# A fused transformer block: one probability plane converted by GpSimd's DMA, and two passes of the first query tile's scores as one matmul

**Trace summary.** One profiled execution on the slowest core, in us unless ns is written; L12 is line 12 of the kernel. 1 busy time (PEld: TensorE's weight loads), 2 busy tenths in 40 slices (PEclk: granted clock), 3 DMA queues, 4 the chain that ended last, 5 costly groups with the idle time before them and its releaser, 6 DMA issues.

```text
span 1561.9 us, 25669 instructions
## 1 busy us (share of the span) xinstructions
PE 1525.5 (98%) x8368; PEld 1327.2 (85%) x8368; DVE 1316.7 (84%) x2818; ACT 1130.4 (72%) x2516; POOL 962.7 (62%) x1208
## 2 busy tenths in 40 slices
PE   7999999999999999999999999999999999999996
PEld 6878888888888888888888888888888877888885
DVE  6888888888888888888888888888888877888877
ACT  5777777778777877777777777777777865555552
POOL 2767666766676667666766676667666744544453
PEclk9999999999999999999999999999999999999999
DMA  9445555556454545465546545554657541111100
GB/s 291 85 84 88 89 115 89 99 87 120 95 89 89 115 88 92 85 118 89 100 83 124 91 88 103 100 89 89 127 90 135 99 122 41 42 54 41 41 15 27
DMA packets 458629, 144.81 MB, mean 93 GB/s; under 512 B 435456, under 2 KB 449792, under 8 KB 458496
## 3 DMA queue, kind: packets, MB, share of 16 engines
q1 hardware_dynamic: 458496, 143.18, 47.1%
HBM read 25.70 MB, written 8.39 MB: 22 GB/s over the span
## 4 chain that ended last, share of the span: by engine, by line
PE 54%; DVE 20%; ACT 15%; issue 6%; DMA 3%; POOL 1%; SPq 0%; DVEq 0%; ACTq 0%
PE ring L791 25%; PE ring L865 8%; PE ring L1413 8%; PE out_ps L879 6%; ACT probs L512 5%; DVE probs L700 4%; PE out_ps L1437 4%; DVE pT_lo L687 4%; ACT half_hi L476 3%; DVE kT_lo L673 2%; ACT kT_hi L458 2%; DMA turned_hi<-half_hi 2%; ACT zT_hi L458 2%; DVE probs L706 1%; DVE v_lo L673 1%
## 5 line engine op out<-in xcount | busy, mean ns | idle before, releaser
L421 POOL TENSOR_TENSOR half_lo<-probs,half_hi 128x512 f16<-128x512 f32 (+3 forms) x512 | 508.0, 1022 | 18.3 <-DMA turned_lo<-half_lo 15.6
L415 POOL TENSOR_SCALAR probs<-probs,row_inv 128x512 f32<-128x512 f32 (+3 forms) x512 | 265.0, 537 | 404.8 <-DVE row_inv L709 404.8
L512 ACT ACTIVATE probs<-probs,neg_max 128x512 f32<-128x512 f32 (+3 forms) x512 | 284.7, 556 | 270.6 <-DVE neg_max L706 270.0
L706 DVE CUSTOM_DVE_ANT_0 probs<-probs,key_rel 128x512 f32<-128x512 f32 (+3 forms) x512 | 263.5, 533 | 56.6 <-DVE probs L700 2.0
L700 DVE TENSOR_SCALAR probs<-ring 128x512 f32<-128x512 f32 (+1 forms) x384 | 227.3, 592 | 2.9 <-POOL half_lo L421 2.2
L476 ACT CAST half_hi<-probs 128x512 f16<-128x512 f32 (+3 forms) x512 | 207.8, 458 | 3.5 <-DMA turned_hi<-half_hi 2.9
L482 ACT ACTIVATE pT_hi<-turned_hi 128x1664 fp32r<-128x1664 f16 x128 | 204.4, 1597 | 0.0
L1069 POOL TENSOR_TENSOR kept_lo<-hid,kept_hi 128x512 fp32r<-128x512 f32 x62 | 103.4, 1694 | 146.2 <-ACT kept_hi L1133 146.2
L687 DVE TENSOR_SCALAR pT_lo<-turned_lo 128x1664 fp32r<-128x1664 f16 x128 | 177.9, 1390 | 1.6 <-DMA turned_lo<-half_lo 1.4
L791 PE MATMUL ring<-kT_hi,qT_hi 128*128 128x512 f32 (+3 forms) x512 | 167.7, 328 | 7.0 <-DVE kT_lo L673 6.9
L865 PE MATMUL ring<-pT_lo,v_hi 128*128 128x512 f32 (+3 forms) x512 | 165.5, 323 | 0.0
(11 more groups left out here) (164 smaller groups left out, 4055.0 us busy)
## 6 DMA issues: line engine op xcount, KB each, us to landing
xin<-x SPq DMA_DIRECT2D x8, 512.0 KB, 4.7
attn_T<-out_T SPq DMA_DIRECT2D x7, 512.0 KB, 3.9
x<-x SPq DMA_DIRECT2D x7, 512.0 KB, 4.0
attn_in<-attn_T SPq DMA_DIRECT2D x7, 512.0 KB, 4.9
out<-y_out SPq DMA_DIRECT2D x7, 512.0 KB, 3.0
wq_raw<-wqT SPq DMA_DIRECT2D x4, 512.0 KB, 10.1
wk_raw<-wkT SPq DMA_DIRECT2D x4, 512.0 KB, 10.5
wv_raw<-wvT SPq DMA_DIRECT2D x4, 512.0 KB, 10.7
```

Of the source, the lines that this page charges most:

```text
L415: pool.tensor_scalar(blk, blk, row_inv[:, n:n + 1], PROB_SCALE, ALU.mult, ALU.mult).then_inc(probs_ready, 1)
L421: pool.tensor_tensor(half[1][:, cols], probs[:, AREA[i]:AREA[i] + WIDTH[i]], half[0][:, cols], ALU.subtract).then_inc(half_lo_ready, 1)
L512: act.activation(blk, blk, ACT.Exp, bias=neg_max[:, i:i + 1], scale=-1.0, accum_out=row_sum[:, n:n + 1]).then_inc(exp_done, 1)
L706: dve.tensor_tensor_reduce(blk, blk, key_rel[:, S - WIDTH[i]:S], -SLOPE[h], 3e38, ALU.add, ALU.min, neg_max[:, i:i + 1]).then_inc(max_read ...
```

**Old kernel.**

| what | value |
|---|---|
| median of three runs | 1565.69 us (1564.74 to 1567.13) |
| profiled execution, its time | 1563.69 us |
| its span, mean granted TensorE clock | 1561.9 us, 0.996 |
| TensorE busy | 1525.5 us, 98% |
| VectorE busy | 1316.7 us, 84% |
| ScalarE busy | 1130.4 us, 72% |
| GpSimd busy | 962.7 us, 62% |
| DMA queues, share of 16 engines | 47.1% |

**Reference program.**

```python
# x: 8 x 512 x 256; 16 heads of 128; all float32
h = layernorm(x) * (1 + ca) + sa
q, k, v = h @ Wq.T, h @ Wk.T, h @ Wv.T              # per head: 512 x 128
scores = clip(q @ k.T / sqrt(128), -1024, 1024)
scores = scores + slope[head] * key_position        # keys after the query: -inf
z = softmax(scores) @ v
x = x + ga * (z @ Wo)
h = layernorm(x) * (1 + cb) + sb
hid = silu(h @ w_gate) * (h @ w_up)                 # 1024 wide
x = x + gb * (keep_2_largest_of_4(hid) @ w_down)
```

**Modification.** The transposed high plane is converted from float16 to float32r by a DMA that GpSimd issues, whose rows are moved in 13 pieces of 128; the low plane is converted by ScalarE in place of VectorE. The factor 1/PROB_SCALE moves from the planes to the copies of z. The high and low part of k lie side by side, so that for the first query tile two passes (high q with high k, high q with low k) are one matmul of 2x128 columns into separate places of the bank; ScalarE copies the second result to SBUF and VectorE adds it to the first. The first tile shares a bank with the second tile now, not with the third. Loads of x and stores of the attention are cut into tiles, and VectorE's split of later weight chunks into halves.

```diff
-BANKS = [[3], [2, 0], [1]]
-BANK_COLS = [(0, 512), (512, 1024), (1024, 1280)]
+BANKS = [[3], [2], [0, 1]]
+BANK_COLS = [(0, 512), (512, 896), (896, 1280)]
+NARROW = slice(0, P)
+NARROW_REST = slice(384, 384 + P)
...
+    kT_both = at("kT_hi", [P, 2, S], F32R)
+    kT = [kT_both[:, s, :] for s in range(2)]
...
+    SLOW_START = 3
...
+        def cast_hi(heads):
+            if heads >= BEHIND:
+                pool.wait_ge(ring_filled, USE["z", heads - BEHIND] + 1)
+            pool.wait_ge(turned_hi_landed, 16 * heads)
+            pool.dma_start(pT[0][:, :, :], turned[0][:, :, :]).then_inc(pT_hi_ready, 16)
...
         def slot(g):                          # GpSimd
+            if g > SLOW_START:
+                cast_hi(g)
             for n, i in enumerate(BLOCK_ORDER):
...
-        def pT_hi(heads):                     # ScalarE
-            act.wait_ge(turned_hi_landed, 16 * heads)
-            act.activation(pT[0][:, :, :], turned[0][:, :, :], ACT.Copy,
-                           scale=1.0 / PROB_SCALE).then_inc(pT_hi_ready, 1)
+        def pT_lo(heads):
+            act.wait_ge(turned_lo_landed, 16 * heads)
+            act.copy(pT[1][:, :, :], turned[1][:, :, :]).then_inc(pT_lo_ready, 1)
...
+            if g > 0:                         # ScalarE, slot
+                act.wait_ge(half_lo_ready, g * TT)
+            act.wait_ge(ring_filled, USE["s", g, 2] + 1)
+            act.copy(probs[:, AREA[0]:AREA[0] + P], ring[USE["s", g, 2] % RING][:, NARROW_REST]).then_inc(narrow_copied, 1)
             for n, i in enumerate(BLOCK_ORDER):
...
-        def pT_lo(heads):                     # VectorE
-            dve.wait_ge(turned_lo_landed, 16 * heads)
-            dve.tensor_scalar(pT[1][:, :, :], turned[1][:, :, :], 1.0 / PROB_SCALE, None,
-                              ALU.mult).then_inc(pT_lo_ready, 1)
...
+                if n == 2:                    # VectorE, slot
+                    blk = probs[:, start:start + P]
+                    dve.wait_ge(narrow_copied, g + 1)
+                    dve.tensor_scalar(probs[:, start + P:end], bank[:, P:end - start], limit, -limit, ALU.min, ALU.max)
+                    dve.tensor_tensor(blk, bank[:, NARROW], blk, ALU.add).then_inc(ring_freed, 1)
+                    dve.wait_ge(ring_freed, USE[use] + 1)
+                    dve.tensor_scalar(blk, blk, limit, -limit, ALU.min, ALU.max).then_inc(narrow_steps, 1)
+                    wait_alone(dve, narrow_steps, g + 1)
...
+                    if i == 0:                # TensorE, scores
+                        both = bank[:, :].rearrange("p (a n) -> p a n", n=P)[:, 0:4:3, :]
+                        pe.matmul(both, qT[0][:, rows], kT_both[:, :, 0:P], start=True, stop=False)
+                        mm = pe.matmul(bank[:, NARROW], qT[1][:, rows], kT[0][:, 0:P], start=False, stop=True)
+                        continue
```

More of the change, by code:

```diff
@@ L53 @@
 TRI = 1280
-BLOCKS_DONE = [1, 3, 4]
+BLOCKS_DONE = [1, 2, 4]
 PLACES = 13
@@ L89, with stored_through @@
 GATE_UP_HI_IN_SLOT = {HEADS - 6: 0, HEADS - 4: 1, HEADS - 3: 2}
+STORE_FROM = 6
+def stored_through(batches):
+    return 16 + 16 * KT * batches
 def slot_uses(g):
@@ L183, in attention_phase @@
     qT = [at(f"qT_{s}", [P, S], F32R) for s in ("hi", "lo")]
-    kT = [at(f"kT_{s}", [P, S], F32R) for s in ("hi", "lo")]
+    kT_both = at("kT_hi", [P, 2, S], F32R)
+    kT = [kT_both[:, s, :] for s in range(2)]
     zT = [at(f"zT_{s}", [P, S], F32R) for s in ("hi", "lo")]
@@ L240, in attention_phase @@
     x_loaded = sem("x_loaded")
+    x_tile_loaded = [sem(f"x_tile_loaded{t}") for t in range(TT)]
     stats_steps = sem("stats_steps")
@@ L251, in attention_phase @@
     max_ready = sem("max_ready")
+    narrow_steps = sem("narrow_steps")
+    narrow_copied = sem("narrow_copied")
     exp_done = sem("exp_done")
@@ L334, in turn_probs @@
             if g > 0:
-                sp.wait_ge(pT_hi_ready, g)
+                sp.wait_ge(pT_hi_ready, 16 * g)
             sp.wait_ge(half_hi_ready, g * TT + TT)
@@ L343, in store_attention, with store_half, load_x @@
         def store_attention(b, src):
-            sp.wait_ge(out_taken, KT * (b + 2))
-            sp.dma_start(attn_T[b].rearrange("(k p) n -> p k n", p=P), src[:, :, :]).then_inc(out_T_free, 16)
-        def load_x(b):
+            for k in range(KT):
+                store_half(b, src, k)
+        def store_half(b, src, k):
+            sp.wait_ge(out_taken, KT * (b + 1) + k + 1)
+            sp.dma_start(attn_T[b, k * P:(k + 1) * P, :], src[:, k, :]).then_inc(out_T_free, 16)
+        def load_x(b, tiles):
             sp.wait_ge(hT_ready, KT * b)
-            sp.dma_start(xin[:, :, :], x[b % B].rearrange("(t p) d -> p t d", p=P)).then_inc(x_loaded, 16)
+            for t in tiles:
+                sp.dma_start(xin[:, t, :], x[b % B, t * P:(t + 1) * P, :]).then_inc(x_tile_loaded[t], 16)
         for g in range(HEADS):
             b, h = divmod(g, H)
[L354 to L360, removed]
+            if b < LAST:
+                if BEHIND <= h < BEHIND + TT:
+                    load_x(b + 1, [h - BEHIND])
+                if b > 0 and STORE_FROM <= h < STORE_FROM + KT:
+                    store_half(b - 1, out_T, h - STORE_FROM)
+            elif h == BEHIND:
+                store_attention(b - 1, out_T)
+                load_x(b + 1, [0, 1])
+            elif h == BEHIND + 1:
+                load_x(b + 1, [2, 3])
+                sp.wait_ge(out_T_free, stored_through(LAST))
+                sp.dma_start(h_full[:, :, :], attn_T[0].rearrange("(k p) n -> p k n", p=P)).then_inc(attn_loaded, 16)
             if GATE_UP_FROM <= g < GATE_UP_FROM + 4:
@@ L417, in slot @@
                 pool.wait_ge(turned_lo_landed, 16 * g)
+            if 0 < g <= SLOW_START:
+                cast_hi(g)
             for n, i in enumerate(BLOCK_ORDER):
@@ L443, in gpsimd_heads @@
             slot(g)
+        cast_hi(HEADS)
         gate_up_lo(3)
@@ L490, in take_out @@
             act.wait_ge(out_summed, b + 1)
-            act.wait_ge(out_T_free, 16 * b + 16)
+            act.wait_ge(out_T_free, stored_through(b))
             act.wait_ge(gate_picked, b + 1)
@@ L514, in slot @@
                 if g >= BEHIND and n == 2:
-                    hi(("z", g - BEHIND), zT[0][:, :])
+                    hi(("z", g - BEHIND), zT[0][:, :], 1.0 / PROB_SCALE)
             if ahead:
@@ L518, in slot @@
             if not ahead:
-                pT_hi(g)
+                pT_lo(g)
             half_hi(g, 0)
             if ahead:
-                hi(("k", g + 1), kT[0][:, :])
+                hi(("k", g + 1), kT[0])
             for n in range(1, TT):
@@ L551, in scalar_heads @@
         weight_hi([5])
-        hi(("k", 0), kT[0][:, :])
+        hi(("k", 0), kT[0])
         hi(("v", 0), v_part(0, 0))
@@ L558, in z_hi @@
         def z_hi(g):
-            hi(("z", g), zT[0][:, :])
+            hi(("z", g), zT[0][:, :], 1.0 / PROB_SCALE)
         tail = Names()
-        tail.z_hi, tail.pT_hi, tail.take_out = z_hi, pT_hi, lambda: take_out(LAST, out_T_last)
+        tail.z_hi, tail.pT_lo, tail.take_out = z_hi, pT_lo, lambda: take_out(LAST, out_T_last)
         return tail
@@ L573, in vector_heads, with weight_lo @@
         dve.tensor_tensor(c_silu[:, :, :], c_sb[:, :, :], c_exp[:, :, :], ALU.mult).then_inc(c_ready, 1)
-        def weight_lo(n):
+        def weight_lo(n, halves=range(2)):
             dve.wait_ge(weights_hi, n + 1)
-            dve.tensor_tensor(weight_chunk(n, 1), chunk_of(raw, n), weight_chunk(n, 0).bitcast(F32),
-                              ALU.subtract).then_inc(weights_lo, 1)
+            dst, whole, first = weight_chunk(n, 1), chunk_of(raw, n), weight_chunk(n, 0).bitcast(F32)
+            size = dst.shape[1] // 2
+            for a in halves:
+                part = slice(a * size, (a + 1) * size)
+                dve.tensor_tensor(dst[:, part, :], whole[:, part, :], first[:, part, :], ALU.subtract).then_inc(weights_lo, 1)
         def statistics(count, tiles=range(TT), src=xin):
-            if tiles[0] == 0:
-                dve.wait_ge(x_loaded, 16 * count)
             for t in tiles:
+                dve.wait_ge(x_tile_loaded[t], 16 * (count - 1))
                 dve.bn_stats(bn[:, t, :], src[:, t, :]).then_inc(stats_steps, 1)
@@ L646, in first_residual @@
         def first_residual():
-            dve.wait_ge(x_loaded, 16 * (B + 1))
+            for t in range(TT):
+                dve.wait_ge(x_tile_loaded[t], 16 * B)
             for n in range(KT):
@@ L699, in slot @@
                 dve.wait_ge(ring_filled, USE[use] + 1)
-                dve.tensor_scalar(probs[:, start:end], ring[USE[use] % RING][:, 0:end - start],
-                                  limit, -limit, ALU.min, ALU.max).then_inc(ring_freed, 1)
-                wait_alone(dve, ring_freed, USE[use] + 1)
+                bank = ring[USE[use] % RING]
+                if n == 2:
[6 more added lines that the diff above has]
+                    wait_alone(dve, narrow_steps, g + 1)
```

(32 more changed lines are left out.)

**After the run.** Slower: a run takes 0.76% more time than it did.

The kernel after takes 1577.87 us (median of four runs, 1574.97 to 1582.05) where the kernel before took 1566.41 us in the same runs: a ratio of 1.0076, 95% interval 1.0061 to 1.0091, so it is slower by 11.5 us. The profiled execution, 1582.05 us, is the longest of the four.

The account below looks back on a forecast made before the run. The prediction took TensorE to bound the head stage: one narrow step saved over 128 heads gives 9 to 14 us, less new waits, so 1565.7 less about 10.7 makes 1555 us, with a range of 1547 to 1582.

Parts of the forecast that it names:

- further gain of 10.7 us: Whole kernel: the likeliest case takes 1565.7 us less about 10.7, giving 1555 us.
- TensorE bounds the heads: Head stage, 60 to 1230 us: TensorE busy 1164.78 of 1170 us, the other engines have room; only matmul time shortens the slot.
- one narrow step of 0.07 to 0.11 us: First query tile's score passes, each head: one 256-column and one 128-column pass replace three, saving 0.07 to 0.11 us.
- The rows that were named for it: Score matmul trace before: a 256-column pass is handed on after 0.18 us, narrow ones after about 0.09 each.
- relieving VectorE of the low plane: VectorE, each head: dropping 1.54 us of low-plane scaling against an extra 128-column add and clip pays almost nothing by itself.
- The likeliest case: Whole kernel: most of the matmul saving is kept, 1555 us; chance of faster 0.58.
- the new waits: Each head: DMA issue must fit GpSimd's 3.67 us idle, the plane land in time, ScalarE's copy await four low halves.
- a saving of 9 to 14 us: Score matmuls over 128 heads: the narrow step saved makes 9 to 14 us, less what new waits eat.
- A ring was seen: GpSimd and ScalarE, each slot: low halves, copy, exponentials, scaling, low halves again form a ring of about 9 us.
- The strongest way to the other side: Each head: DMA issue outlasts GpSimd's idle time or pieces land late; TensorE waits about 0.2 us, 1580 us; slower 0.30.
- the 7 us: Converting DMA, each head: it must land before the next attention, some 7 us after the last attention freed the plane.

**Why the prediction was wrong.**

**The main cause.** The change was slower because the merged matmul's add and second clip on VectorE lie in a ring of ScalarE and VectorE that is nearly as long as TensorE's slot; a ring is a chain of instructions in which each releases the next and the last releases the first of the next slot. With those two instructions left out and everything else as changed, the kernel took 1566.2 us instead of 1577.9; with three passes put back, 1564.6. The second cause is the DMA issue's place in the first three heads: issued ahead of the row scaling there, too, the kernel took 1570.2 us.

Leaving out the add only brings back the time of the kernel before; the further gain of 10.7 us that was predicted stays missing. In the profile of that run the middle six batches took 905.1 us, 11.3 less than before, but the first batch took 5.2 and the last one 3.3 us more, and what lies outside the heads 2.0 us more.

**The ring, from the trace of the kernel after.** ScalarE's first exponential and what follows until the next (start us, us, what):

```profile
803.51 0.72 ACT L559 ACTIVATE probs<-probs,neg_max 128x512 f32<-128x512 f32 x1 [2.37 <-DVE neg_max L761]
...
804.58 0.42 DVE L749 TENSOR_SCALAR probs<-ring 128x256 f32<-128x256 f32 x1
...
804.91 0.28 DVE L750 TENSOR_TENSOR probs<-ring,probs 128x128 f32<-128x128 f32 x1
805.23 0.23 DVE L752 TENSOR_SCALAR probs<-probs 128x128 f32<-128x128 f32 x1
805.60 0.29 DVE L761 CUSTOM_DVE_ANT_0 probs<-probs,key_rel 128x128 f32<-128x128 f32 x1
...
805.94 0.40 ACT L559 ACTIVATE probs<-probs,neg_max 128x128 f32<-128x128 f32 x1 [0.53 <-DVE neg_max L761]
...
809.69 0.60 ACT L501 ACTIVATE v_hi<-ring 128x512 fp32r<-128x512 f32 x1
810.18 1.59 ACT L525 CAST pT_lo<-turned_lo 128x1664 fp32r<-128x1664 f16 x1
810.33 0.69 DVE L723 TENSOR_TENSOR v_lo<-ring,v_hi 128x512 fp32r<-128x512 f32 x1 [0.71 <-ACT v_hi L501]
810.93 0.68 DVE L755 TENSOR_SCALAR probs<-ring 128x512 f32<-128x512 f32 x1
811.76 0.71 DVE L761 CUSTOM_DVE_ANT_0 probs<-probs,key_rel 128x512 f32<-128x512 f32 x1
...
812.51 0.72 ACT L559 ACTIVATE probs<-probs,neg_max 128x512 f32<-128x512 f32 x1 [0.30 <-DVE neg_max L761]
```

From 803.51 to 812.51 are 9.00 us, and neither engine waits for TensorE on the way; TensorE, behind after a longer slot, waits for them (0.33 us for the low part of k). VectorE's clip, add, second clip and maximum have to end before ScalarE's third exponential (0.53 us idle); ScalarE's chores after it end with the high part of v; VectorE waits 0.71 us for that, and then makes the low part, the clip and the maximum that release the next first exponential. TensorE's slot is 9.27 us, so 0.27 us of room is left, against about 0.8 us with three passes (9.38 minus 0.81 that VectorE waits for the scores). Whatever else falls into the ring, a gate, a layer norm or a late transfer, then comes out on TensorE: the conversion of the low plane ends on ScalarE at 811.77, and the attention that needs it starts at 811.87.

The starts of the attention show how often. Undisturbed, its first matmul comes 0.12 us after the last score pass. In 32 of the 96 slots of the middle six batches it came more than 0.2 us after that pass, each time 0.10 us after ScalarE had ended the low plane; without the add and second clip in 23 slots, with three passes put back in 7. Of these 96 slots 38 kept the undisturbed 9.27 us (within 0.02 us), 63 without the add and second clip; with three passes 77 kept their 9.37 us.

In the middle six batches the 0.10 us saved in 96 heads is 9.6 us; measured against the kernel with three passes, the merge made them 6.6 us longer (907.1 to 913.7), so 16 us of new waits ate it.

Point by point:

- That TensorE bounds the heads, busy 1164.78 of 1170 us, held for most slots of the kernel before, but not for all: its slots in the middle six batches averaged 9.55 us where an undisturbed one took 9.37, 17 us in 96 heads of which the busy time shows little. It was taken to stay so, and that failed: with nearly full VectorE and ScalarE in a ring, 98% busy says nothing of how far behind the next bound is. With the merged matmul alone, and VectorE still converting the low plane in 1.34 us, the kernel took 1622.9 us and its slots were 9.75 us.
- That one narrow step of 0.07 to 0.11 us is saved a head was right: an undisturbed slot fell from 9.37 to 9.27 us. The rows that were named for it do not give it, as a pass of 256 columns at 0.18 us and a narrow one at about 0.09 make 0.27 of the three narrow passes' 0.28; the merged pass handed on after 0.12 us (811.01 to 811.13).
- That relieving VectorE of the low plane pays almost nothing by itself came out in the sum, but by luck: with three passes put back the kernel took 1564.6 us against 1564.8 before, as its middle six batches gained 9.3 us (916.4 to 907.1) and the start, the last batch and the rest lost as much. Nor was it an idle gift: with the planes still converted by ScalarE and VectorE the merge lost 58 us, with the rest of the change 13.
- "The likeliest case keeps most of the matmul saving" is the step that failed: the new waits, put at next to nothing beside a saving of 9 to 14 us, took about 16 us in the middle six batches alone, measured against the kernel with three passes put back. The prediction offset the added add and clip against the removed conversion, 1.54 us, as sums of busy time. They stand at another place of the ring, ahead of the third exponential.
- A ring was seen, "about 9 us, hardly below the slot", but drawn through GpSimd's low halves and ScalarE's copy, and not counted. Its length was near (9.00 us); its path was not: without the copy the kernel still took 1575.5 us.
- The strongest way to the other side was that issuing the DMA holds GpSimd too long or the plane lands late, so that TensorE waits in each head and the time is 1580 us. It was near in time and wrong in cause for most heads. The issue took 0.61 us and the plane landed after 3.7 us (median), well inside the 7 us: in the 96 slots of the middle six batches it was there at least 1.0 us before the attention. It came last in heads 0 to 2 and, near the end, in heads 120, 121 and 126, and held TensorE up by 0.5 to 2 us in each. Between 180 and 1100 us TensorE's list of waits (total us, times, longest) holds no wait for the converting DMA:

```profile
PE ring L847 <- DVE kT_hi L723: 1.7, 5, 0.6
PE out_ps L941 <- DVE zT_lo L726: 0.3, 1, 0.3
PE ring L927 <- issue: 0.3, 1, 0.3
```

- The start was not looked at. The first slots have weight chunks on VectorE and the conversion behind the scaling; the four slots of heads 1 to 4 took 48.5 us, before 41.8, and 42.8 with the DMA issued ahead of the scaling there too.

Left open: both repairs in one kernel (no add on VectorE, the DMA ahead of the scaling in all heads) were not tried, nor the merged matmul without both the copy and the add, so no run shows its saving arrive in the total. The last batch takes 147.7 us or more in the kernels with the DMA conversion, where the kernel before takes 144.7; the late plane of heads 120 and 121 is part of it in the kernel after, the rest is open.

**What to carry to other kernels.**

When one engine is 98% busy, ask for the length of the next ring before shortening that engine's work: start at an instruction that recurs once a slot, follow what released it, and add up without the waits for the busy engine; the difference is all that can be gained. A helper instruction that a merged matmul needs is priced by the instruction that waits for it, not by busy time that was freed elsewhere. And a copy that fills a gap of its engine can cost next to nothing, while 0.5 us a head on the releasing side cost 11.6 us here.

**What was not expected of the hardware.**

- VectorE's subtraction of 128x512 with both inputs in SBUF takes 0.68 us alone and took 3.52 us behind a sequence of DMA issue and four subtractions on GpSimd. The Trainium skill, SBUF — State Buffer, "Summary: rules for kernel authors", says that when VectorE has two SBUF inputs and GpSimd's instruction reads SBUF, the second one to issue fully blocks until the first finishes. The trace agrees that one blocks the other (GpSimd's low halves took 3.97 us in place of 3.04 where VectorE got in); but right behind the DMA issue VectorE waited for four instructions, not one. The issue alone does not explain it: with the weight chunks whole and late, a subtraction with no issue right ahead waited out two of them (1.53 us). Why is open.
- Without VectorE's conversion of the low plane, GpSimd's low halves got faster by themselves: 508.0 us of busy time before, 400.1 after, for the same 512 instructions. With the merged matmul alone, where VectorE still converts, they took 504.1; with three passes put back and the conversion moved, 399.6.

```profile
L463 POOL TENSOR_TENSOR half_lo<-probs,half_hi 128x512 f16<-128x512 f32 (+3 forms) x512 | 400.1, 805 | 12.1 <-DMA turned_lo<-half_lo 12.0
```

- The pieces of the rows do not show as packets: 18432 packets of that queue in 128 conversions are 144 each, which is one for each of the 128 rows and 16 more, where 13 pieces a row would be 1664.
- The conversion mostly lands after about 3.7 us, in 32 of 128 heads after 4.2 to 6.2 us, and once far later (minimum, median and maximum over the heads after 60 us): issued 0.24 us after a transpose (116.96 and 116.72 us), it landed 11.9 us later and the transpose 12.5 us after its own issue, and TensorE stood idle 6.54 us until the attention. That the two were issued together is not shown to be the cause: one issued 0.07 us after a transpose, at 106.70 us, landed after 4.0 us.

```profile
DMA to landing us min/median/max: 3.7/3.7/11.9
```
